# Decoder layer on eight cores: cross probabilities divided by their sums while they are turned, one distance matrix, smaller first loads, fp32 cross projections, a new order

## The chip, the cores and the metric

One Trainium2 chip, eight cores. Each core runs the same program on its own four of the 32 sequences; nothing passes between cores. The time is the device time of the slowest core, in microseconds (us).

## The reference

Per sequence: x is 112 x 256, the context 375 x 256, 16 heads of 16 channels, everything fp32.

```
q = x @ Wq + bq;  lat = gelu(x @ Wkd + bkd);  lat = lat[:, :64] + lat[:, 64:]
k, v = split(lat @ Wku + bku)
x = layernorm(x + softmax(causal(q k^T / 4)) v @ Wo + bo)                 # self attention

q = x @ xWq + xbq;  k, v = split(ctx @ xWkv + xbkv)
bias[h, i, j] = -slope[h] * |j - i - (375 - 112)|,  slope[h] = 2^(-(h+1)/2)
x = layernorm(x + softmax(q k^T / 4 + bias) v @ xWo + xbo)                # cross attention

probs = softmax(x @ router.T);  top 2 of 8 experts, weights = top / (sum(top) + 1e-6)
x = layernorm(x + sum over the two of weight * (x @ expert + prob))
```

## The kernel before

Each core holds its four batches (sequences) in SBUF and goes through self attention, cross attention and experts for each. Every engine's steps are written out in one list by hand, `for step, *at in (...): step(*at)`, so an engine does them in exactly this order, and steps of different batches and stages are interleaved: while cross attention of batch 0 runs, self attention of batch 3 is still going on, and the experts of batch 0 begin before cross attention of batch 3 is through. Semaphores link the engines. Eight PSUM banks are given out by a table (`BANKS`); TensorE waits in `take` until the last user of a bank has read it.

*Loads.* All DMAs are issued by SyncE (SP) in one list. Constants come as `columns` (biases, latent weights and the identity matrix `eye`), the weights, the causal mask, and `alibi`, 16 matrices of 112 x 375, one per head, in four parts. The turned x comes in two loads of two batches each (`xT`), the turned context in one load per batch into `ctx_sb`. Steps `after` make SP wait for an earlier load before it issues the next.

*Self attention.* Latent, queries and keys are computed on TensorE for a pair of batches at once (L373, L423), values for a batch (L431). The scores go by rows strips of 32 (`place`), four heads per bank (L442). VectorE adds the mask and takes the maximum (L861), GpSimd subtracts it (L1124), ScalarE takes the exponential (L688), TensorE turns the probabilities (L452, a transpose against `eye`), ScalarE or VectorE copies them out ("take", chosen by `TAKEN_SELF`). The weighted sum (L463) has values with a column of ones beside them, so that the sum of the probabilities comes out as row 16 of each head. `heads_turned` (L367) turns the result to have queries on the partitions, VectorE divides by the sum (`normalised`, L878 and L881), `turned` (L361) turns it back, and it is projected (L373).

*Cross attention.* Keys and values of a batch are projected from the context in three products of fp32r parts, hi x lo, lo x hi and hi x hi (`split_products`, L380); the parts of the context are made by GpSimd (`ctx_hi`, `ctx_rest`, L1132 and L1136), those of the weights by ScalarE and VectorE (`kv_hi`, `kv_rest`). The queries are projected in fp32 (L373). Queries and keys are split again on GpSimd (L1142, L1145), and the scores of a quad of four heads are three such products per head (L522). For each head VectorE adds the head's alibi matrix, scales, and takes the maximum (`max_cross`, L923), ScalarE takes the exponential (L740). Then TensorE turns a quad's probabilities in three chunks of keys, four transposes each (`turned_cross`, L533), 48 such groups in all; ScalarE or VectorE takes them (`TAKEN_CROSS`), and `weighted_cross` (L546) multiplies with the values and ones. The rest, `out_cross_turned`, `att_cross`, `att_cross_turned` and `out_cross`, is as for self attention. There are three buffers of probabilities of a quad, and two of turned ones.

*Experts.* All eight experts are computed for every row in fp32r parts (L380, two experts side by side), and VectorE adds them with coefficients (L1014), which are zero but for the chosen two. The last step is the layernorm and the store.

## Time and profile before

| | |
|---|---|
| median of 3 runs | 151.83 us (150.48 to 151.97) |
| the profiled execution, device time | 149.79 us |
| its span on the slowest core (core 4), first to last instruction | 148.0 us |
| spans of the eight cores | 144.4 to 148.0 us |
| busy TensorE matmul / weight load | 134.9 us (91%) / 108.9 us (74%) |
| busy VectorE / ScalarE / GpSimd | 109.3 / 92.7 / 76.4 us |
| matmul instructions | 1498 |
| bytes moved by DMA | 10.29 MB |

The times of instructions come from the one profiled execution, so a sum made from them stands against its 149.79 us, not against the median. TensorE's matmuls are pipelined: the busy time of one begins before that of the one before it has ended, so what a group costs the engine is read from the start of it to the start of the next, or from the pieces of the chain.

### The profile page before, as it was taken

Reading aid. Unit: us, or ns where it says so; the run is one execution under the profiler, and the core shown is the slowest. Engines: PE = TensorE matmul, PEld = TensorE weight load, DVE = VectorE, ACT = ScalarE, POOL = GpSimd, SP = SyncE. Lnnn points to the kernel's source line nnn. Section 1 sums busy time; section 2 is a strip of 40 time slices with the busy share of each in tenths; the row PEclk is TensorE's granted clock in tenths of the full one; section 3 lists DMA queues with packets and bytes.
Section 4 is the critical chain, followed back from the end, with each engine's and each line's share of the span. In section 5 each row is a group of like instructions: output and inputs, shape, how many; then the busy total and the mean of one; then the engine's idle time right before and its main releaser. Section 6 shows DMA issues by size and latency. Waiting matters only on the chain.

```text
span 148.0 us, 4271 instructions; the slowest of 8 cores (144.4 to 148.0 us)
## 1 busy us (share of the span) xinstructions
PE 134.9 (91%) x1498; PEld 108.9 (74%) x1498; DVE 109.3 (74%) x451; ACT 92.7 (63%) x209; POOL 76.4 (52%) x102
## 2 busy tenths in 40 slices
PE   6993999999989999999999999999999999799910
PEld 2483998679977688878889787788978777577700
DVE  1034563979499979678878867998997858999891
ACT  4123575846776999999999978989986331101000
POOL 8408939989999899814336944140031301330501
PEclk9998699999999999999999999999999999999995
DMA  4789899916900024400000000000000001001011
GB/s 125 169 256 290 200 237 246 239 33 149 267 9 2 18 93 146 142 0 4 0 4 2 4 0 2 4 0 4 0 7 0 0 4 31 0 0 31 2 31 31
DMA packets 4484, 10.29 MB, mean 70 GB/s; under 512 B 576, under 2 KB 2880, under 8 KB 4464
## 3 DMA queue, kind: packets, MB, share of 16 engines
q1 hardware_dynamic: 4464, 10.03, 25.1%
q8 instruction: 12, 0.20, 0.5%
q14 instruction: 8, 0.07, 0.1%
HBM read 9.57 MB, written 0.46 MB: 68 GB/s over the span
## 4 chain that ended last, share of the span: by engine, by line
PE 62%; DMA 13%; issue 10%; POOL 6%; DVE 4%; ACT 2%; SPq 2%; POOLq 0%; DVEq 0%
PE bank L380 16%; PE bank L533 15%; PE bank L373 8%; PE bank L546 8%; PE bank L522 7%; DMA xT<-in_x_turned_dram 6%; DMA w_stage<-in_w_staged_dram 4%; DMA wku<-in_w_keys_dram 3%; PE bank L452 3%; POOL probs_s L1124 2%; DVE probs_s L861 2%; PE bank L367 2%; PE bank L361 2%; POOL ctxT_lo L1136 1%; POOL rstd L1107 1%
## 5 line engine op out<-in xcount | busy, mean ns | idle before, releaser
L740 ACT ACTIVATE probs_x<-probs_x,nmax_x 112x375 f32<-112x375 f32 x64 | 35.7, 606 | 1.7 <-DVE nmax_x L923 1.7
L923 DVE CUSTOM_DVE_ANT_0 probs_x<-bank,alibi_sb 112x375 f32<-112x375 f32 x64 | 31.7, 544 | 5.1 <-PE bank L522 4.8
L533 PE MATMUL bank<-columns_sb,probs_x 112*128 112x112 f32 (+1 forms) x192 | 27.7, 269 | 0.0
L533 PEld LDWEIGHTS bank<-columns_sb,probs_x 112*128 112x128 f32 (+1 forms) x192 | 21.3, 155 | 5.2 <-issue 3.8
L653 ACT ACTIVATE probsT_x<-bank 128x448 f32<-128x448 f32 (+1 forms) x34 | 18.1, 542 | 5.9 <-PE bank L533 5.8
L1107 POOL TENSOR_TENSOR rstd<-veps,minus_half 112x1 f32<-112x1 f32 x12 | 6.8, 563 | 28.1 <-DVE veps L891 24.3
L1124 POOL TENSOR_TENSOR probs_s<-probs_s,nmax_s 112x448 f32<-112x448 f32 x16 | 15.7, 1000 | 3.6 <-DVE nmax_s L861 3.5
L861 DVE CUSTOM_DVE_ANT_0 probs_s<-bank,causal_sb 112x112 f32<-112x112 f32 x64 | 13.1, 267 | 3.1 <-PE bank L442 3.0
L380 PE MATMUL bank<-wexp_hi,x2T_lo 128*112 128x512 f32 x32 | 13.4, 417 | 0.0
L380 PE MATMUL bank<-wexp_lo,x2T_hi 128*112 128x512 f32 x32 | 12.6, 395 | 0.0
L380 PE MATMUL bank<-wexp_hi,x2T_hi 128*112 128x512 f32 x32 | 12.6, 394 | 0.0
L546 PE MATMUL bank<-probsT_x,v_x 128*32 128x112 f32 (+1 forms) x384 | 12.3, 263 | 0.0
L1101 POOL TENSOR_TENSOR wexp_lo<-w_stage,wexp_hi 128x1024 fp32r<-128x1024 f32 x4 | 9.6, 2388 | 3.3 <-ACT wexp_hi L650 3.1
L1014 DVE SCALAR_TENSOR_TENSOR acc<-bank,coefficients,acc 112x256 f32<-112x256 f32 x20 | 8.7, 478 | 2.5 <-PE bank L380 2.4
L546 PEld LDWEIGHTS bank<-probsT_x,v_x 128*32 128x32 f32 (+1 forms) x384 | 8.8, 110 | 2.2 <-issue 0.6
L937 DVE COPY probsT_x<-bank 128x448 f32<-128x448 f32 (+1 forms) x14 | 8.7, 619 | 2.2 <-PE bank L533 2.2
L452 PE MATMUL bank<-columns_sb,probs_s 112*112 112x112 f32 x64 | 9.1, 264 | 1.0 <-ACT probs_s L688 0.7
L688 ACT ACTIVATE probs_s<-probs_s 112x448 f32<-112x448 f32 x16 | 9.2, 576 | 0.0
L1172 POOL TENSOR_TENSOR sq<-exp 112x2 f32<-112x2 f32 x4 | 0.8, 194 | 15.9 <-DVE den L981 15.9
L452 PEld LDWEIGHTS bank<-columns_sb,probs_s 112*112 112x112 f32 x64 | 6.7, 133 | 2.8 <-ACT probs_s L688 2.1
L870 DVE COPY probsT_s<-bank 112x448 f32<-112x448 f32 x7 | 4.4, 624 | 5.7 <-PE bank L452 5.7
L837 DVE SCALAR_TENSOR_TENSOR q_s<-bank,columns_sb 128x448 f32<-128x448 f32 x4 | 2.5, 680 | 8.0 <-PE bank L373 8.0
(133 smaller groups left out, 335.3 us busy)
## 6 DMA issues: line engine op xcount, KB each, us to landing
alibi_sb<-in_alibi_dram SPq DMA_DIRECT2D x4, 656.2 KB, 10.9
w_stage<-in_w_staged_dram SPq DMA_DIRECT2D x4, 512.0 KB, 4.9
ctx_sb<-in_ctx_turned_dram SPq DMA_DIRECT2D x4, 375.0 KB, 4.7
w_outs_sb<-in_w_outs_dram SPq DMA_DIRECT2D x1, 768.0 KB, 10.2
w_stage<-in_w_kv_dram SPq DMA_DIRECT2D x1, 512.0 KB, 7.6
xT<-in_x_turned_dram SPq DMA_DIRECT2D x2, 224.0 KB, 5.8
x_in<-in_x_dram SPq DMA_DIRECT2D x4, 112.0 KB, 8.5
out_dram<-y SPq DMA_DIRECT2D x4, 112.0 KB, 1.9
```

What stands on the lines that cost most here:

```text
L373: mm = pe.matmul(dst, lhsT(g), rhs(g), start=(g == 0), stop=(g == HALF - 1))
L380: mm = pe.matmul(dst, lhsT(l, g), rhs(r, g), start=(g == 0 and l == 1), stop=(g == HALF - 1 and l + r == 0))
L452: mm = pe.transpose(dst[0:T, j * T:(j + 1) * T], probs_s[r][:, j * T:(j + 1) * T], eye_f[0:T, 0:T])
L522: mm = pe.matmul(dst[r][0:T, 0:EVEN_KEYS], q_parts[b % 2][a][row:row + STRIP, head, m, :], k_parts[b % 2][c][row:row + STRIP, m, :], start ...
L533: mm = pe.transpose(dst[0:kn, r * T:(r + 1) * T], probs_x[quad % 3][:, r, k0:k0 + kn], eye_f[0:T, 0:T])
L546: mm = pe.matmul(held["ot", b][row:row + STRIP, j * T:(j + 1) * T], v_x[b % 2][0:kn, c, m * HEADS // 2 + 2 * r + head, :], probsT_x[quad % ...
L653: return nc.scalar.activation(dst, src, ACT.Copy)
L740: nc.scalar.activation(probs_x[quad % 3][:, r, :], probs_x[quad % 3][:, r, :], ACT.Exp, bias=nmax_x[:, quad % 3, r:r + 1], scale=-1.0).the ...
L861: last = nc.vector.tensor_tensor_reduce(out=probs_s[r][:, j * T:(j + 1) * T], in0=held["ss", b, r][0:T, j * T:(j + 1) * T], in1=causal_sb[ ...
L923: nc.vector.tensor_tensor_reduce(out=probs_x[quad % 3][:, r, :], in0=held["sx", b, j, r][0:T, 0:KEYS], in1=alibi_sb[:, STRIPS * j + r, :], ...
L1101: nc.gpsimd.tensor_tensor(weights_parts(1, k), w_stage[k % 2][:], weights_parts(0, k).bitcast(F32), ALU.subtract).then_inc(s["weights_lo"], 1)
L1124: nc.gpsimd.tensor_tensor(lowered, lowered, least, ALU.subtract).then_inc(s["lowered_s_sb"], 1)
```

## The change

Six things, in one diff:

- *Division while turning.* The exponentials of cross attention also give their sums (`accum_out`). VectorE takes the reciprocals of a quad's four sums (`inverse_cross`), GpSimd multiplies the identity matrix with each of them (`scales_cross`), and `turned_cross` is no longer a transpose against the identity but an fp32 matmul against this diagonal, which turns and divides. The values have zeros beside them instead of ones, and each of two neighbouring heads adds its 32 columns into the same rows of the bank, so that the weighted sums of a batch are the turned attention. `out_cross_turned`, `att_cross` and the two turning steps of cross attention go.
- *One distance matrix.* Instead of 16 alibi matrices one matrix of distances is loaded; the slope of the head is the scale of VectorE's instruction, and the queries are divided by it (`xscale`), in four instructions instead of two.
- *First loads.* The identity becomes a load of its own, later; the turned x comes as batch 0, batch 1, and batches 2 and 3 (`UNITS`), and latent, queries and keys of self attention go by these units; self values' weights load apart from keys'. SP has no `after` steps any more. Context loads alternate between two buffers and wait for the projections of two batches before.
- *fp32 cross projections.* `keys_cross` and `values_cross` are plain fp32 matmuls of the context and weights as loaded; `ctx_hi`, `ctx_rest`, `kv_hi`, `kv_rest` go.
- *Warm-up.* Nine instead of eight matmuls, and a filling of three instead of two.
- *Order.* New lists for all engines, new banks, a new split of the takes (self: 5 instead of 7 on VectorE of 16; cross: 20 instead of 14 of 48).

```diff
-TAKEN_SELF = "vavaavvaavavaaav"
-TAKEN_CROSS = "aavaaaaaaaaaavaaavvavvavaaaavaaavvavvvaavaaaaaaa"
+TAKEN_SELF = "avaavvaavavaaaaa"
+TAKEN_CROSS = "vvvvvaavvavvavaaaavaaaaavvvvaavavaavvavaaaaaaaaa"
+UNITS = ((0,), (1,), (2, 3))
...
+            def load_distance():
+                const("distance", distance_sb[:], distance)
...
             def load_ctx(b):
-                since(sp, s["ctxT_lo"], b)
-                sp.dma_start(ctx_sb[:, :, 0:KEYS], ctx_turned[b]).then_inc(ctx_loaded, 16)
+                since(sp, s["kx_mm"], (b - 1) * HALF)
+                since(sp, s["vx_mm"], (b - 1) * NC)
+                sp.dma_start(ctxT[b % 2][:], ctx_turned[b]).then_inc(ctx_loaded[b % 2], 16)
...
-                (load_columns,), (load_xT, 0), (load_keys,), (after, "columns"), (load_queries,), (load_causal,),
-                (after, "xT"), (load_ctx, 0), (load_kv,), (after, "keys"), (load_xT, 1), (load_outs,),
-                (load_bias_rows,), (load_x, 0), (load_ctx, 1), (load_alibi, 0), (load_x, 1), (load_alibi, 1),
-                (load_alibi, 2), (load_x, 2), (load_alibi, 3), (load_ctx, 2), (load_x, 3), (stage_weights, 0),
-                (stage_weights, 1), (load_ctx, 3), (stage_weights, 2), (stage_weights, 3), (store, 0), (store, 1),
-                (store, 2), (store, 3),
+                (load_columns,), (load_xT, 0), (load_queries,), (load_keys,), (load_causal,), (load_xT, 1),
+                (load_xT, 2), (load_values,), (load_eye,), (load_ctx, 0), (load_kv,), (load_outs,),
+                (load_bias_rows,), (load_x, 0), (load_distance,), (load_ctx, 1), (load_x, 1), (load_x, 2),
+                (stage_weights, 0), (load_ctx, 2), (load_x, 3), (stage_weights, 1), (load_ctx, 3),
+                (stage_weights, 2), (stage_weights, 3), (store, 0), (store, 1), (store, 2), (store, 3),
...
             def keys_cross(b, m):
...
-                split_products(dst[:, 0:EVEN_KEYS], lambda t, g: xwkv[t][:, g, m * P:(m + 1) * P],
-                               lambda t, g: ctxT[t][:, g, :]).then_inc(s["kx_mm"], 1)
+                contracted(dst[:, 0:KEYS], lambda g: xwkv[:, g, m * P:(m + 1) * P], lambda g: ctxT[b % 2][:, g, :])\
+                    .then_inc(s["kx_mm"], 1)
...
             def turned_cross(b, j, c):
+
                 quad = b * QUADS + j
                 pe.wait_ge(s["probs_x_sb"], (quad + 1) * STRIPS)
+                pe.wait_ge(s["scales_x_sb"], quad + 1)
                 k0, kn = CHUNKS[c]
                 dst = take(("tx", b, j, c), *taken_by("x", quad * NC + c))
                 for r in range(STRIPS):
-                    mm = pe.transpose(dst[0:kn, r * T:(r + 1) * T], probs_x[quad % 3][:, r, k0:k0 + kn],
-                                      eye_f[0:T, 0:T])
+                    mm = pe.matmul(dst[0:kn, r * T:(r + 1) * T], probs_x[quad % 3][:, r, k0:k0 + kn],
+                                   scales_x_sb[quad % 2][:, r * T:(r + 1) * T], start=True, stop=True)
                 mm.then_inc(s["turned_x_mm"], 1)
...
             def weighted_cross(b, j):
...
-                        mm = pe.matmul(held["ot", b][row:row + STRIP, j * T:(j + 1) * T],
-                                       v_x[b % 2][0:kn, c, m * HEADS // 2 + 2 * r + head, :],
+                        mm = pe.matmul(held["ot", b][row:row + STRIP, m * T:(m + 1) * T],
+                                       own_values(v_x[b % 2][0:kn, c], m, r, head),
                                        probsT_x[quad % 2][0:kn, c, r * T:(r + 1) * T],
-                                       start=(c == 0), stop=(c == NC - 1))
+                                       start=(head == 0 and c == 0), stop=(head == 1 and c == NC - 1))
...
                 nc.scalar.activation(probs_x[quad % 3][:, r, :], probs_x[quad % 3][:, r, :], ACT.Exp,
-                                     bias=nmax_x[:, quad % 3, r:r + 1], scale=-1.0).then_inc(s["probs_x_sb"], 1)
+                                     bias=nmax_x[:, quad % 3, r:r + 1], scale=-1.0,
+                                     accum_out=sums_x[:, quad % 3, r:r + 1]).then_inc(s["probs_x_sb"], 1)
...
-            def out_cross(b):
+            def att_cross_turned(b):
                 act.wait_ge(s["pv_x_mm"], (b + 1) * QUADS)
-                since(act, s["otr_x_mm"], b)
-                copied(o_x[:], held["ot", b][:, 0:QCOLS]).then_inc(s["o_x_sb"], 1)
...
+                for h in range(2):
+                    for m in range(HALF):
+                        at = h * HALF + m
+                        last = nc.vector.tensor_scalar(q_x[:, h, m, :], held["qx", b][:, m * T:(m + 1) * T],
+                                                       xbq_col[:, m:m + 1], xscale_col[:, at:at + 1],
+                                                       ALU.add, ALU.mult)
...
+            def inverse_cross(b, j):
+                quad = b * QUADS + j
+                dve.wait_ge(s["probs_x_sb"], (quad + 1) * STRIPS)
+                nc.vector.reciprocal(rsum_x[:, quad % 3, :], sums_x[:, quad % 3, :]).then_inc(s["rsum_x_sb"], 1)
...
                 nc.vector.tensor_tensor_reduce(
                     out=probs_x[quad % 3][:, r, :], in0=held["sx", b, j, r][0:T, 0:KEYS],
-                    in1=alibi_sb[:, STRIPS * j + r, :], scale=-SCALE, scalar=TOP, op0=ALU.add, op1=ALU.min,
+                    in1=distance_sb[:], scale=-SLOPES[head_of(*place(j, r))], scalar=TOP, op0=ALU.add, op1=ALU.min,
                     accum_out=nmax_x[:, quad % 3, r:r + 1]).then_inc(s["lowered_x_sb"], 1)
...
+            def scales_cross(b, j):
+
+                quad = b * QUADS + j
+                if quad == 0:
+                    awaited(pool, "eye")
+                pool.wait_ge(s["rsum_x_sb"], quad + 1)
+                since(pool, s["turned_x_mm"], (quad - 1) * NC)
+                nc.gpsimd.tensor_tensor(scales_x_sb[quad % 2][:].rearrange("p (h k) -> p h k", k=T),
+                                        eye_f[0:T, 0:T].unsqueeze(1).broadcast_to([T, QUADS, T]),
+                                        rsum_x[:, quad % 3, :].unsqueeze(2).broadcast_to([T, QUADS, T]), ALU.mult)\
+                    .then_inc(s["scales_x_sb"], 1)
```

## Rows read from the trace of the kernel before

**Rows 1.** Busy time by stage, core 4: us, each engine, PEclk, DMA share, GB/s

```profile
0.00:12.00 12.00, 10.10 (x62) 6.32 (x62) 1.71 (x3) 3.27 (x7) 5.53 (x15) 1.00 0.70 193
12.00:24.00 12.00, 9.63 (x59) 9.04 (x56) 6.95 (x37) 7.33 (x14) 9.23 (x10) 0.86 0.90 238
24.00:60.00 36.00, 34.74 (x475) 29.05 (x474) 29.44 (x159) 27.61 (x61) 33.57 (x36) 1.00 0.43 114
60.00:120.00 60.00, 60.00 (x796) 49.23 (x794) 48.40 (x175) 51.30 (x116) 22.38 (x30) 1.00 0.03 9
```

**Rows 2.** The chain that ended last, by line, share of the span

```profile
PE bank L380 16%; PE bank L533 15%; PE bank L373 8%; PE bank L546 8%; PE bank L522 7%; DMA xT<-in_x_turned_dram 6%; DMA w_stage<-in_w_staged_dram 4%; DMA wku<-in_w_keys_dram 3%; PE bank L452 3%; POOL probs_s L1124 2%; DVE probs_s L861 2%; PE bank L367 2%; PE bank L361 2%; POOL ctxT_lo L1136 1%; POOL rstd L1107 1%
```

**Rows 3.** Pieces of that chain, 50 to 110 us: start us, us, what

```profile
52.03 1.05 PE bank L380 x6
...
53.08 0.39 PE bank L533 x4
...
58.78 0.54 PE bank L533 x4
...
59.31 0.44 PE bank L367 x4
...
97.45 0.72 PE bank L380 x6
...
106.50 0.19 PE bank L361 x2
...
108.38 0.86 PE bank L373 x4
```

**Rows 4.** Timeline of TensorE, 71.2 to 72.9 us: start us, us, instruction

```profile
71.22 1.11 PE L373 MATMUL bank<-x1T,w_outs_sb 128*128 128x112 f32 x8
72.17 0.58 PE L533 MATMUL bank<-columns_sb,probs_x 112*119 112x112 f32 x4
72.68 0.43 PE L522 MATMUL bank<-k_x_hi,q_x_lo 32*112 32x376 f32 x4
```

**Rows 5.** Timeline of TensorE, 7 to 20 us

```profile
7.42 1.78 PE L373 MATMUL bank<-xT,wq 128*128 128x224 f32 x8 [0.30 <-DMA wq<-in_w_queries_dram]
...
9.03 0.92 PE L423 MATMUL bank<-latT,wku 128*128 128x224 f32 x4
...
11.03 1.05 PE L442 MATMUL bank<-k_s,q_s 32*112 32x112 f32 x32 [0.21 <-ACT k_s L661]
...
14.45 1.86 PE L373 MATMUL bank<-xT,columns_sb 128*128 128x224 f32 x4 [2.37 <-DMA xT<-in_x_turned_dram]
...
19.03 0.55 PE L452 MATMUL bank<-columns_sb,probs_s 112*112 112x112 f32 x4
```

**Rows 6.** Groups on ScalarE by form: count, busy us, mean ns, idle before

```profile
L653 ACT ACTIVATE probsT_x<-bank 128x448 f32<-128x448 f32 x24 | 13.0, 542 | 3.8 <-PE bank L533 3.6
...
L688 ACT ACT_TABLE_LOAD x1 | 1.3, 1283 | 0.0
...
L771 ACT ACTIVATION_READ_ACCUMULATOR exps<-logits,ntop 112x1 f32 x4 | 0.8, 193 | 0.0
```

**Rows 7.** Groups on VectorE and GpSimd by form

```profile
L861 DVE CUSTOM_DVE_ANT_0 probs_s<-bank,causal_sb 112x112 f32<-112x112 f32 x64 | 13.1, 267 | 3.1 <-PE bank L442 3.0
...
L878 DVE RECIPROCAL rsum_x<-bank 112x16 f32<-112x16 f32 x4 | 1.0, 256 | 0.5 <-PE bank L367 0.5
...
L1124 POOL TENSOR_TENSOR probs_s<-probs_s,nmax_s 112x448 f32<-112x448 f32 x16 | 15.7, 1000 | 3.6 <-DVE nmax_s L861 3.5
...
L1136 POOL TENSOR_TENSOR ctxT_lo<-ctx_sb,ctxT_hi 128x752 fp32r<-128x752 f32 x4 | 7.1, 1787 | 0.2
```

**Rows 8.** Timeline of all engines, 127 to 146 us

```profile
127.00 1.09 PE L373 MATMUL bank<-w_outs_sb,attT_x 128*112 128x256 f32 x4 [0.78 <-ACT attT_x L661]
...
140.81 0.39 PE L380 MATMUL bank<-wexp_hi,x2T_hi 128*112 128x512 f32 x1
...
145.31 0.41 DVE L896 TENSOR_SCALAR y<-y,mv,rstd 112x256 f32<-112x256 f32 x1 [0.67 <-POOL rstd L1107]
```

More of the change, by code:

```diff
@@ new lines @@
+    ("wo_x", 3): 7, ("x1T", 0): 1, ("x1T", 1): 1, ("x1T", 2): 2, ("x1T", 3): 3, ("x2T", 0): 0, ("x2T", 1): 3,
+    ("x2T", 2): 3, ("x2T", 3): 0,
+}
+TAKEN_SELF = "avaavvaavavaaaaa"
+TAKEN_CROSS = "vvvvvaavvavvavaaaavaaaaavvvvaavavaavvavaaaaaaaaa"
+CONSTANTS = ("columns", "eye", "queries", "keys", "values", "causal", "kv", "outs", "bias_rows",
+             "distance")
+UNITS = ((0,), (1,), (2, 3))
+COLUMNS = {"bkd": 1, "bq": 2 * HALF, "bk": HALF, "bv": HALF, "xbq": HALF, "xscale": 2 * HALF, "xbk": HALF, "xbv": HALF,
@@ L180, in decoder_kernel @@
         x2 = [sb(f"x2_{p}", [T, C]) for p in range(2)]
+        x2T = [split(f"x2T{p}", [P, HALF, T]) for p in range(2)]
         top8 = sb("top8", [T, 8])
@@ L268, in all_taken, with unit, head_of @@
             since(eng, s[f"taken_{kind}_dve"], taken_count(kind, "v", n))
+        def unit(b):
+            u = [b in batches for batches in UNITS].index(True)
+            at = (b - UNITS[u][0]) * T
+            return u, slice(at, at + T)
+        def head_of(m, row, head):
+            return m * HEADS // 2 + row // D + head
         def place(j, r):
@@ L918, in max_cross @@
                 quad = b * QUADS + j
-                if b == 0 and r == 0:
-                    awaited(dve, f"alibi{j}")
+                if quad + r == 0:
+                    awaited(dve, "distance")
                 dve.wait_ge(s["scores_x_mm"], quad * STRIPS + r + 1)
@@ L1206, in shape_constants @@
     import numpy as np
-    slopes = np.asarray([2.0 ** (-8.0 * (h + 1) / HEADS) for h in range(HEADS)], np.float32)
+    slopes = np.asarray(SLOPES, np.float32)
     q = np.arange(T)
@@ L1215, in shape_constants @@
         "causal": causal,
-        "alibi": np.stack([-slopes[h] * far / np.float32(SCALE) for h in heads], axis=1),
+        "distance": -far,
         "channels": np.concatenate([np.arange(h * D, (h + 1) * D) for h in heads]),
+        "xscale": np.stack([np.where(np.arange(P) // D % 2 == h,
+                                     np.float32(SCALE) / slopes[m * HEADS // 2 + np.arange(P) // STRIP * 2 + h], 0)
+                            for h in range(2) for m in range(HALF)], axis=1).astype(np.float32),
         "own": np.stack([(np.arange(P) // D % 2 == h) for h in range(2)], axis=1).astype(np.float32),
```

544 lines of the change are left out of this document (260 added, 284 removed), and 64 rows, old and new, of the table BANKS.

## The prediction

> **What bounds the kernel now.** The page shows core 4, the slowest, with a span of 148.0 us; the profiled execution took 149.79 us, so 1.8 us lie outside the span, and the median of the three runs (151.83) is 2.0 above it. I read the busy time by stage first [rows 1]: from 24 us on TensorE's matmul rows are busy for 34.7 of 36 us, then 60.00 of 60. ScalarE, VectorE and GpSimd are busy too, but none of them without gaps. A busy TensorE is a weak sign, since its matmuls overlap, so I went to the chain of work that ended last [rows 2, 3]: from 50 us on it is TensorE's own instructions one behind the other, piece against piece, with no other engine in between; transposes of the cross probabilities (L533) alone are 15% of the span, 22.2 us for 48 groups, 0.46 us a group. The only waits of TensorE that count are at the start and at one place near the end: it stands 2.37 us before 14.45 us for the second load of the turned x, and reaches the first transpose of self probabilities at 19.03 us [rows 5]; at 127.00 us it has stood 0.78 us for the attention of the last batch [rows 8]. After TensorE's last matmul (140.81 us) comes a fixed rest, the last weighted sums and the layernorm, up to the normalisation at 145.31 us and the store [rows 8]. So the time is: start until TensorE is full, plus TensorE's work, plus that rest of some 7 us. An edit is worth what it changes in the first two.
>
> **The change part by part.** TensorE first; pieces of the chain are time on the path, so I count in them, not in busy times.
>
> *Turned probabilities, now with the inverse sums.* The transpose becomes a true fp32 matmul of the same stationary operand (112 rows, 128 columns) against a 112-column diagonal. The trace tells the two apart by count: L533 has four instructions for its four transposes, while four fp32 matmuls written in one step (the queries of cross attention, also 112 columns) are eight instructions, and take from 71.22 to 72.17 us, 0.95; the next group of four transposes takes from 72.17 to 72.68 [rows 4]. So 192 instructions become 384. What is one of the new ones worth? Lower bound: the step of a transpose, 0.39 us for four ahead of a full-height matmul [rows 3], so 0.78 for eight, and the 0.07 by which the mean group (0.46) lies above 0.39, because a change to small tiles follows many of them (0.54 ahead of such a change [rows 3]), is paid once as before: 0.85 us, 0.39 more than now. Upper bound: the 0.95 of the eight [rows 4] and the same 0.07, so 0.56 more. The stationary operand is the one that the transposes already load, so I stay near the lower end: 0.43 more. Times 48: +20.6 us (18.7 to 26.9). A gain is excluded, since each group issues twice the instructions over the same columns. Nothing hides it: the chain holds TensorE alone there.
>
> The Trainium skill (Perfetto Trace Analysis, section Transposes) says to use transpose for a logical transpose and not a standard matmul, because transposes skip the arithmetic; it speaks against this part, and the trace agrees so far as its counts show two instructions for a matmul against one for a transpose [rows 4]. The Trainium skill (FP8 and Floating Point Precision, section TensorE Precision Notes) gives a true fp32 matmul four passes through the array; 112 columns in four passes at 2.4 GHz would be, as an estimate, 0.75 us for a group and would make this term +13.9 in place of +20.6 us and the whole 161.8 us. The trace doesn't agree in full: its group took 0.95 us [rows 4], and I go by that row.
>
> *fp32 cross projections.* Keys: six matmuls of split parts take 1.05 us [rows 3]; two fp32 matmuls of 375 columns are four instructions. Four fp32 instructions of 256 columns take 0.86 [rows 3], 0.84 ns a column, so 1.26 us: +0.2, eight times, +1.7. Values: 0.72 becomes 0.86 [rows 3]: +0.14, twelve times, +1.7. A switch included in the old pieces may be included in the new as well; I take +3 (2.2 to 3.4). What it frees is elsewhere: GpSimd's splitting of the context (1.79 us a batch [rows 7], and its cast), one conversion of weights on ScalarE and one on VectorE.
>
> *What leaves TensorE.* The values are accumulated in the right rows, so the turning of the heads (0.44 us, four times) and of the attention (0.19, four times) go [rows 3]: -2.5 us. The weighted sums keep their 12 matmuls per quad.
>
> *Self projections in units of one, one and two batches.* The first pair's 16 instructions take 0.20 us each (eight from 7.42 to 9.03 [rows 5]); as 32 instructions of half the columns at 0.119 [rows 4] they take 3.8 instead of 3.2: +0.6.
>
> Sum on TensorE: 20.6 + 3 - 2.5 + 0.6 = +21.7 us.
>
> *Start.* Smaller first loads, without waits of SP between them, should bring the queries' weights and the second batch's x before TensorE asks for them, and kv, which no longer needs splitting, as well. Today the scores start at 11.03 us and the transposes 8.0 us later [rows 5], because GpSimd does two context steps first, and ScalarE's table switch waits for the late second load. Scores of 1.05 us [rows 5], four maxima of 0.20, GpSimd's 1.0 [rows 7], a table load of 1.28 [rows 6] and, as my estimate, 0.8 for exponential and handoffs are 4.9 us; with scores at 9.6 (weights 1.4 us earlier, an estimate) the first transpose starts at 14.5 us: 4.5 earlier. The keys and values of units 1 and 2 (some 1.6 us of TensorE) are then not yet done: 2.9 remain. The stretch from 12 to 24 us, now at a mean granted clock of 0.86 [rows 1] behind the 2.37 us wait, should run at 1.00: 0.14 times 12 is 1.7 more. I take -4.5 us for the sum of 4.6 (0 to -6.5). The queue of DMAs: SP now waits for the projections of batch 0 before it loads context 2, and behind it stand x 3 and the expert weights 1 to 3; ScalarE needs weights 1 some ten steps later, the experts far later. Covered; if not, ScalarE stands for one landing.
>
> *End.* The last batch's attention goes from the weighted sums by one ScalarE step to its projection, so the 0.78 us wait should shrink: -0.5 (0 to -0.8).
>
> *Beside the path.* Each of the 64 exponentials on ScalarE gets a read of its accumulator, 193 ns by the router's [rows 6]: up to +12.3 us, while the four copies of heads, the weight conversion and, on balance, four takes, all of 0.54 but the conversion [rows 6], move away or vanish, so about +7 net on 92.7 us. VectorE gets 16 reciprocals (0.25 each [rows 7]), four takes on balance, loses the attention's division and a conversion: about +3 on 109. GpSimd gets 16 diagonals of the size of its self subtraction (1.0 us each [rows 7]) and loses as much in context splitting. TensorE's stage grows by 20 us, so all three have more room per quad than now: I cost them at nothing on the path, and what they cost if not is the first rival. One distance matrix instead of sixteen removes 15 of 16 such loads; the slopes move into an immediate and the queries' scale, same instruction count on VectorE in the maxima: nothing.
>
> Net: 21.7 - 4.5 - 0.5 = +16.7 us. From 149.8 for the profiled execution to 166.5, and from the median of 151.83 to 168.5.
>
> **Rivals.** *TensorE is kept waiting for the diagonals.* The turn of a quad now waits, behind its last exponential, for a read (0.19), a reciprocal (0.25) that stands in VectorE's queue, and a 1.0 us step that stands in GpSimd's, where a weight step may be ahead of it. With handoffs that is 1.6 us more latency. For it: ScalarE is already busy 51.3 of 60 us in the middle stage [rows 1]. Against it: three buffers of probabilities, and TensorE has 5 us or more of work per quad. If a quarter of the latency shows, 0.4 us for each of 16 quads, +6.4: 175 us.
>
> *The order gives back far more than the start.* New banks and a new order could remove gaps I can't see in the chain. Against it: from 50 us on the only one is that of 0.78 us. Only the stage before could give, 24 to 50 us, perhaps 5: 158 to 163 us.
>
> *Faster: a matmul with a diagonal costs what a transpose costs.* If the group stayed at 0.46 us (both bounded by the loading of the stationary operand, and the second pass hidden), the sum would be 3 - 2.5 + 0.6 - 5 = -4: 148 us. It decides from below 0.08 us more per group. Against it: the doubled count and the 0.95 us for eight [rows 4].
>
> **How the numbers follow.** The forecast's case (163 to 174) 0.70, waiting for diagonals (to 181) 0.16, a larger gain by the order 0.07, faster by the rival's cause 0.05, a balance of several at no change 0.02. The ends of the terms add to +11 and +28; leaving out what is beyond the two sides, the range is 162 to 177. Within 1% of before is what a measurement of this kernel can't tell from no change: faster 0.05, same 0.02, slower 0.93.
>
> **What would show it.** Right: L533's successor has 384 instructions and a group of it takes 0.85 to 0.95 us in the chain, which stays TensorE's from 50 us on; four fp32 instructions in 1.26 and 0.86 us for keys and values; first transpose of self probabilities near 14.5 us; some 7 us behind the last matmul. Wrong: groups of 0.5 us; waits of the turning matmuls for GpSimd's diagonals of several us in sum; a TensorE that stands between 15 and 50 us.

## The result and the profile after

The changed kernel takes 170.82 us (median of four runs, 169.09 to 171.27), against 151.84 us (150.48 to 151.97) for the kernel before on the same chip: a ratio of 1.131 [1.125, 1.137], slower by 19.0 us where 16.7 had been forecast. Its profiled execution took 170.52 us against 149.79, so 20.7 us lie between the two traces that are compared here. The slowest core is core 2 with a span of 168.7 us. Some executions of several kernels here fall into a slower state, in which cores of a die run at a mean granted clock of 0.81 to 0.83; the ratios, with their 95% intervals in brackets, compare executions outside that state, and the medians take in all.

The page first: busy engines, and the chain of work that ended last, by engine and by line.

```profile
PE 157.7 (93%) x1644; PEld 128.6 (76%) x1644; DVE 115.7 (69%) x472; ACT 96.9 (57%) x267; POOL 80.2 (48%) x109
...
PE 79%; issue 8%; DVE 5%; DMA 3%; POOL 2%; ACT 1%; SPq 0%; POOLq 0%; DVEq 0%
```

Then the busy time by stage, core 2 (columns as in [rows 1], which these answer to).

```profile
12.00:24.00 12.00, 11.06 (x124) 9.50 (x123) 7.63 (x56) 9.52 (x22) 6.95 (x9) 1.00 0.65 176
24.00:60.00 36.00, 34.20 (x355) 26.50 (x354) 27.00 (x112) 24.50 (x66) 26.65 (x32) 0.95 0.21 70
60.00:120.00 60.00, 60.00 (x712) 51.25 (x714) 42.95 (x166) 42.55 (x122) 30.32 (x36) 1.00 0.01 2
```

TensorE is as full as before, 60.00 of 60 us in the middle, and the three other engines are less busy there than they were: ScalarE 42.55 against 51.30 us, VectorE 42.95 against 48.40. The work for the other engines is spread over a longer time; none of them has taken over. Whatever the change costs in this stage has to be in TensorE's own work, so the next view is its pieces of the chain (start us, us, what), which answer to [rows 2, 3]. The chain is TensorE's alone from 47.5 to 148.1 us; from 42.95 to 47.4 us it runs mostly over VectorE's cross maxima (L937), a take and a normalisation. The whole chain by line gives L555, the turning matmul, 27.1% of 168.7 us, 45.7 us, where L533 had 22.2.

```profile
26.14 1.28 PE bank L384 x4
...
84.15 0.88 PE bank L555 x8
85.03 0.87 PE bank L384 x4
85.90 0.83 PE bank L555 x8
86.73 0.70 PE bank L542 x8
...
88.67 0.71 PE bank L573 x24
89.39 1.07 PE bank L555 x8
90.46 0.89 PE bank L384 x8
...
93.16 1.01 PE bank L555 x8
```

A group has eight instructions now instead of four. It takes 0.88 us for a chunk of 128 keys and 0.83 for the one of 119 where the work just before it has stationary operands of full size (L384), and 1.07 and 1.01 where it follows small tiles, that is stationary operands of 32 columns (L573) or 32 rows (L542). On average it is 45.7 / 48 = 0.95 us against 0.46. That is +23.5 us, more than the whole difference; the rest of the kernel became 2.8 us shorter.

Where the rest moved is in TensorE's timeline (start us, us, instruction, idle before and its releaser; [rows 5] and [rows 8] are the lines of before):

```profile
14.12 0.57 PE L468 MATMUL bank<-eye_sb,probs_s 112*112 112x112 f32 x4 [0.94 <-ACT probs_s L705]
...
27.73 1.05 PE L456 MATMUL bank<-k_s,q_s 32*112 32x112 f32 x32
30.34 0.39 PE L372 MATMUL bank<-eye_sb,x 112*128 112x112 f32 x2 [1.55 <-issue]
...
32.12 1.89 PE L384 MATMUL bank<-x1T,w_outs_sb 128*128 128x112 f32 x8
...
52.08 1.15 PE L384 MATMUL bank<-x1T,w_outs_sb 128*128 128x112 f32 x8
...
161.69 0.40 PE L391 MATMUL bank<-wexp_hi,x2T_hi 128*112 128x512 f32 x1
...
165.95 0.41 DVE L902 TENSOR_SCALAR y<-y,mv,rstd 112x256 f32<-112x256 f32 x1 [0.67 <-POOL rstd L1118]
```

The 2.37 us wait for the turned x is gone and the first transpose of self probabilities starts at 14.12 us, 4.9 us earlier than before. But TensorE now stands 1.55 us before 30.34 us, and behind it the same eight instructions take 1.89 us that take 1.15 at 52.08 us. Behind its last expert matmul at 161.69 us stand the same 7 us as before.

The profile puts the stand down to nothing ("issue"), but the kernel says what the matmul at 30.34 us (`x1_turned`) waits for: the normalised x of batch 0, which VectorE writes in L902. In the timeline of all engines:

```profile
27.75 2.35 POOL L1112 TENSOR_TENSOR wexp_lo<-w_stage,wexp_hi 128x1024 fp32r<-128x1024 f32 x1
27.76 2.48 DVE L902 TENSOR_SCALAR x<-y,mv,rstd 112x256 f32<-112x256 f32 x1 [0.67 <-POOL rstd L1118]
```

That normalisation ends at 30.24 us, 0.1 us before TensorE starts again, and takes 2.48 us where the same line and shape take 0.41 at 165.95 us. GpSimd splits expert weights (L1112) in just this time. Whether the one slows the other isn't tested, but the slow instruction and the stand of 1.55 us are in the profiled execution of every kernel below that keeps the new order.

The slow stretch behind the stand, with the 1.89 us at 32.12 us in it, is not on every core. Two cores of the same execution in the list of cores, with span and mean granted clock:

```profile
core 2: 168.7 us, clock 0.979
...
core 5: 167.0 us, clock 0.991
```

The stage from 24 to 36 us, of core 2 in the first row and of core 5 in the second:

```profile
24.00:36.00 12.00, 10.45 (x106) 8.34 (x105) 8.76 (x43) 5.70 (x13) 7.96 (x9) 0.86 0.01 1
...
24.00:36.00 12.00, 10.45 (x115) 8.20 (x114) 9.92 (x45) 6.90 (x17) 8.37 (x10) 1.00 0.01 1
```

On core 5 TensorE stands the same 1.55 us, and the granted clock stays 1.00. Of the eight cores four (0, 1, 2, 4) have a mean of 0.86 in this stretch, so part of it at 1.2 GHz, and they are the four longest, 167.9 to 168.7 us; the four at 1.00 take 166.4 to 167.0. The execution of 169.09 us, with all cores at means of 0.988 to 0.996, ends at 166.5 to 167.2 us on every core. In the kernel before it was core 4 alone in the stretch from 12 to 24 us, behind its 2.37 us wait [rows 1, 5], and it too was the slowest of its eight. But there core 1 had a mean of 0.86 from 0 to 12 us, behind a wait of 1.72 us, and ended at 146.4 us, before cores 2 and 5 (147.4 and 147.0), whose clock fell in neither stretch.

At last what the forecast held to be hidden. The groups of the new steps (count, busy us, mean ns, idle before):

```profile
L1137 POOL TENSOR_TENSOR scales_x<-eye_sb,rsum_x 112x448 f32<-112x448 f32 x16 | 15.2, 950 | 29.1 <-DVE rsum_x L889 28.0
...
L753 ACT ACTIVATION_READ_ACCUMULATOR probs_x<-probs_x,nmax_x 112x1 f32 x64 | 12.3, 192 | 0.0
```

And the waits (us in total, times, longest), GpSimd's for the sums and then TensorE's:

```profile
POOL scales_x L1137 <- DVE rsum_x L889: 28.0, 9, 6.6
...
PE bank L372 <- issue: 1.6, 1, 1.6
...
PE bank L555 <- DVE nmax_x L937: 0.2, 1, 0.2
```

GpSimd waits for the inverse sums 28 us in all, which costs nothing: TensorE has no wait for a diagonal. Its one wait at L555 is 0.2 us, put down to VectorE.

### The profile page after: what moved, and what is told of

It is laid out like the page before. It is cut to its first block, busy times and chain, and to the rows that moved or that the text cites. A ratio compares the mean times of both kernels' runs of the same rounds, so it can differ in the third digit from the quotient of the medians.

```text
span 168.7 us, 4634 instructions; the slowest of 8 cores (166.4 to 168.7 us)
## 1 busy us (share of the span) xinstructions
PE 157.7 (93%) x1644; PEld 128.6 (76%) x1644; DVE 115.7 (69%) x472; ACT 96.9 (57%) x267; POOL 80.2 (48%) x109
## 4 chain that ended last, share of the span: by engine, by line
PE 79%; issue 8%; DVE 5%; DMA 3%; POOL 2%; ACT 1%; SPq 0%; POOLq 0%; DVEq 0%
PE bank L555 27%; PE bank L384 20%; PE bank L573 7%; PE bank L542 6%; PE bank L391 6%; PE bank L468 3%; DMA wq<-in_w_queries_dram 3%; PE bank L456 2%; PE bank L479 2%; DVE probs_x L937 2%; PE bank L372 1%; PE bank L378 1%; PE bank L445 1%; PE bank L436 1%; ACT L705 1%
## 5 line engine op out<-in xcount | busy, mean ns | idle before, releaser
L555 PEld LDWEIGHTS bank<-scales_x,probs_x 112*128 112x128 f32 (+1 forms) x384 | 46.6, 189 | 6.2 <-issue 2.6
L555 PE MATMUL bank<-scales_x,probs_x 112*128 112x112 f32 (+1 forms) x384 | 51.1, 277 | 0.2 <-DVE nmax_x L937 0.2
L937 DVE CUSTOM_DVE_ANT_0 probs_x<-bank,distance_sb 112x375 f32<-112x375 f32 x64 | 32.2, 542 | 6.7 <-PE bank L542 6.1
L1137 POOL TENSOR_TENSOR scales_x<-eye_sb,rsum_x 112x448 f32<-112x448 f32 x16 | 15.2, 950 | 29.1 <-DVE rsum_x L889 28.0
L947 DVE COPY probsT_x<-bank 128x448 f32<-128x448 f32 (+1 forms) x20 | 12.5, 623 | 11.3 <-PE bank L555 11.2
L384 PE MATMUL bank<-xwkv,ctxT 128*128 128x256 f32 (+1 forms) x48 | 12.7, 388 | 0.0
L753 ACT ACTIVATION_READ_ACCUMULATOR probs_x<-probs_x,nmax_x 112x1 f32 x64 | 12.3, 192 | 0.0
L573 PE MATMUL bank<-probsT_x,v_x 128*32 128x112 f32 (+1 forms) x384 | 12.1, 262 | 0.0
L384 PE MATMUL bank<-ctxT,xwkv 128*128 128x375 f32 x32 | 11.9, 495 | 0.0
L573 PEld LDWEIGHTS bank<-probsT_x,v_x 128*32 128x32 f32 (+1 forms) x384 | 8.8, 110 | 2.1 <-issue 1.0
L468 PE MATMUL bank<-eye_sb,probs_s 112*112 112x112 f32 x64 | 9.0, 262 | 0.9 <-ACT probs_s L705 0.9
L1112 POOL TENSOR_TENSOR wexp_lo<-w_stage,wexp_hi 128x1024 fp32r<-128x1024 f32 x4 | 9.4, 2362 | 0.2
L468 PEld LDWEIGHTS bank<-eye_sb,probs_s 112*112 112x112 f32 x64 | 6.9, 134 | 3.3 <-issue 2.4
```

The costliest lines, as they stand in the source:

```text
L384: mm = pe.matmul(dst, lhsT(g), rhs(g), start=(g == 0), stop=(g == HALF - 1))
L468: mm = pe.transpose(dst[0:T, j * T:(j + 1) * T], probs_s[r][:, j * T:(j + 1) * T], eye_f[0:T, 0:T])
L555: mm = pe.matmul(dst[0:kn, r * T:(r + 1) * T], probs_x[quad % 3][:, r, k0:k0 + kn], scales_x_sb[quad % 2][:, r * T:(r + 1) * T], start=Tru ...
L573: mm = pe.matmul(held["ot", b][row:row + STRIP, m * T:(m + 1) * T], own_values(v_x[b % 2][0:kn, c], m, r, head), probsT_x[quad % 2][0:kn, ...
L753: nc.scalar.activation(probs_x[quad % 3][:, r, :], probs_x[quad % 3][:, r, :], ACT.Exp, bias=nmax_x[:, quad % 3, r:r + 1], scale=-1.0, acc ...
L937: nc.vector.tensor_tensor_reduce(out=probs_x[quad % 3][:, r, :], in0=held["sx", b, j, r][0:T, 0:KEYS], in1=distance_sb[:], scale=-SLOPES[h ...
```

## The experiments

The chain says that the turning matmul is the whole loss. The first four runs test that, in both directions, and the first rival with it. Where a run is compared with before, it is with that kernel's runs on the same chip.

**The matmul turned back into a transpose, in the changed kernel.**

```diff
-  mm = pe.matmul(dst[0:kn, r * T:(r + 1) * T], probs_x[quad % 3][:, r, k0:k0 + kn],
-                 scales_x_sb[quad % 2][:, r * T:(r + 1) * T], start=True, stop=True)
+  mm = pe.transpose(dst[0:kn, r * T:(r + 1) * T], probs_x[quad % 3][:, r, k0:k0 + kn],
+                    eye_f[0:T, 0:T])
```

> The changed kernel with one edit: the cross probabilities are turned by transposes against the identity again; the diagonals are still made and waited for, but not used, so the division by the sums is left out. My account (the doubled matmuls on TensorE's path are the loss): 192 instructions less, 48 groups of 0.46 instead of 0.95 us, so 23 us less than the changed kernel, 147 to 149 us, below the kernel before. Rival (TensorE waits for the diagonals): the waits stay, so at most a third of the 19 us comes back, about 165 us.

Measured: 148.35 us (147.01 to 149.29), ratio to before 0.984 [0.979, 0.990]. One call changed, and 22.5 us of the 170.82 are gone. The kernel leaves out the division, so it isn't one that could be used; it prices the matmul. The engines on its page:

```profile
PE 134.3 (92%) x1452; PEld 104.3 (72%) x1452; DVE 113.2 (78%) x472; ACT 94.9 (65%) x267; POOL 79.9 (55%) x109
```

And pieces of its chain:

```profile
89.08 0.53 PE bank L555 x4
89.62 0.88 PE bank L384 x4
90.50 0.41 PE bank L555 x4
...
92.14 0.87 PE bank L384 x4
93.01 0.39 PE bank L555 x4
```

There are 192 instructions fewer, and PE busy falls by 23.4 us. Behind full-size work a group of four takes 0.39 us with 128 keys (93.01 us) and 0.41 with 119 (90.50), behind small tiles 0.53. Everything else of the change is still in this kernel, the diagonals and the wait for them included: together it is worth 1.6% of 150.75 us, 2.4 us faster. In this execution no core's clock fell between 12 and 36 us, though TensorE again stands 1.55 us there, and the spans lie within 144.5 to 145.4 us; in other executions of this kernel cores with a mean of 0.978 to 0.983 end at 146.2 to 147.4 us.

**The same edit the other way round, in the kernel before.**

```diff
-  mm = pe.transpose(dst[0:kn, r * T:(r + 1) * T], probs_x[quad % 3][:, r, k0:k0 + kn],
-                    eye_f[0:T, 0:T])
+  mm = pe.matmul(dst[0:kn, r * T:(r + 1) * T], probs_x[quad % 3][:, r, k0:k0 + kn],
+                 eye_f[0:T, 0:T], start=True, stop=True)
```

> The kernel before with one edit: the 192 transposes of cross probabilities are fp32 matmuls against the identity, with the same result. My account: 48 groups of 0.95 instead of 0.46 us, +23 us on 151.8, 173 to 176 us. Rival (the loss of the changed kernel came mostly from its new order and the other parts): +10 us or less, up to 162.

Measured: 174.87 us, ratio 1.165 [1.152, 1.177], +24.1 us. Two groups of its chain:

```profile
81.00 0.83 PE bank L533 x8
81.83 0.70 PE bank L522 x11
82.53 1.07 PE bank L533 x8
```

The same 0.83 and 1.07 as in the changed kernel. So the price belongs to the operation and not to the diagonals, the new order or the new banks.

**No diagonals: the matmul against a constant identity, without the reciprocals, the diagonals and the wait.**

```diff
   pe.wait_ge(s["probs_x_sb"], (quad + 1) * STRIPS)
-  pe.wait_ge(s["scales_x_sb"], quad + 1)
...
-                 scales_x_sb[quad % 2][:, r * T:(r + 1) * T], start=True, stop=True)
+                 eye_f[0:T, 0:T], start=True, stop=True)
...
-  (inverse_cross, 0, 0), (take_self, 2, 2), (norm_self, 1), (max_cross, 0, 2, 0),
+  (take_self, 2, 2), (norm_self, 1), (max_cross, 0, 2, 0),
...
-  (bias_x, 3), (lower_self, 2, 3), (bias_x1, 0), (keys_parts, 1, 0), (scales_cross, 0, 0),
+  (bias_x, 3), (lower_self, 2, 3), (bias_x1, 0), (keys_parts, 1, 0),
```

> The changed kernel with fp32 matmuls against the constant identity: no reciprocals, no diagonals, no wait for them; the division is left out, the doubled matmuls stay. My account: TensorE is still alone on the path, so within 1% of the changed kernel, 169.5 to 171. Rival (waits for the diagonals): several us less, 164 to 167.

Measured: 171.16 us, ratio 1.138 [1.125, 1.152]. Sixteen reciprocals and 16 diagonals of 0.95 us are gone (the division is left out), and no time with them. The first rival, a TensorE that waits for diagonals, has nothing to stand on.

**As that, and without the sums that ScalarE reads out.**

```diff
-  bias=nmax_x[:, quad % 3, r:r + 1], scale=-1.0,
-  accum_out=sums_x[:, quad % 3, r:r + 1]).then_inc(s["probs_x_sb"], 1)
+  bias=nmax_x[:, quad % 3, r:r + 1], scale=-1.0).then_inc(s["probs_x_sb"], 1)
```

> The kernel with matmuls against the identity and without diagonals, where the exponentials of cross attention give no sums either (64 reads of the accumulator on ScalarE, 192 ns each, are gone); the division is left out. My account: ScalarE has slack beside TensorE, so no change from the kernel with sums, within 1% of it, 169 to 171. Rival (ScalarE's 12 us count): some of the 12 us come back, 160 to 166.

Measured: 170.77 us, ratio 1.138 [1.127, 1.149]. The 64 reads cost nothing either. ScalarE's busy time falls from 96.9 to 91.6 us, by 0.08 us for each read, though each has a row of 192 ns.

**Can the same be computed without the matmul's price?** Three ways. First the old one: whole heads accumulated, turned, divided and turned again, put into the new order, with everything else of the change kept (the diff is of the changed kernel; the steps were added to the lists of all engines by hand).

```diff
-  mm = pe.matmul(dst[0:kn, r * T:(r + 1) * T], probs_x[quad % 3][:, r, k0:k0 + kn],
-                 scales_x_sb[quad % 2][:, r * T:(r + 1) * T], start=True, stop=True)
+  mm = pe.transpose(dst[0:kn, r * T:(r + 1) * T], probs_x[quad % 3][:, r, k0:k0 + kn],
+                    eye_f[0:T, 0:T])
...
+  def out_cross_turned(b):
+      pe.wait_ge(s["o_x_sb"], b + 1)
+      heads_turned(take(("otr_x", b), s["att_x_sb"], b + 1), o_x).then_inc(s["otr_x_mm"], 1)
+
+  def att_cross_turned(b):
+      pe.wait_ge(s["att_x_sb"], b + 1)
+      turned(take(("atr_x", b), s["attT_x_sb"], b + 1), att_x).then_inc(s["atr_x_mm"], 1)
```

> Everything of the change but the division while turning: transposes against the identity, ones beside the values, and the turning and dividing of the kernel before (out_cross_turned, att_cross, att_cross_turned) put back into the new order; computes the reference. My account: the transposed variant without division took 148.4, and the turning of heads and attention adds 4 x (0.44 + 0.19) = 2.5 us to TensorE; 150 to 151.5, equal to the kernel before within 1%. Rival (removing the sums, reciprocals and diagonals from the other engines gives something too): 147 to 149.

Measured: 160.9 us, ratio 1.070 [1.063, 1.077]: the expectation was missed by 10 us. Waits of TensorE in it, by releaser:

```profile
PE bank L391 <- DVE acc L946: 1.9, 2, 1.7
...
PE bank L372 <- DVE nmax_x L862: 1.3, 1, 1.3
PE bank L384 <- DVE att_x L831: 1.1, 1, 1.1
...
PE bank L378 <- ACT o_x L631: 0.8, 1, 0.8
```

These are waits that neither the changed kernel nor the first experiment has, 5.1 us of them here, for steps that I put in by hand (`att_x`, `o_x`) or, it seems, whose neighbours they pushed back. The clock has a share too: the spans of this execution go from 156.1 us (core 4, mean clock 0.987) to 159.2 (core 3, 0.966), some 3 us. With the 2.5 us of the turns that is 10.6 of the 12.5 us above the first experiment; the rest stays open. The run suggests that the written order has no room for late steps; it doesn't say what the old normalisation costs in an order made for it, which the kernel before shows.

**Second: GpSimd multiplies the exponentials themselves, and TensorE transposes.**

```diff
-  since(pool, s["turned_x_mm"], (quad - 1) * NC)
-  nc.gpsimd.tensor_tensor(scales_x_sb[quad % 2][:].rearrange("p (h k) -> p h k", k=T),
-                          eye_f[0:T, 0:T].unsqueeze(1).broadcast_to([T, QUADS, T]),
-                          rsum_x[:, quad % 3, :].unsqueeze(2).broadcast_to([T, QUADS, T]), ALU.mult)\
+  nc.gpsimd.tensor_tensor(probs_x[quad % 3][:], probs_x[quad % 3][:],
+                          rsum_x[:, quad % 3, :].unsqueeze(2).broadcast_to([T, QUADS, KEYS]), ALU.mult)\
```

(and the turning matmul a transpose again, as in the first experiment)

> The changed kernel, but GpSimd multiplies a quad's exponentials (112 x 1500) in place by the inverse sums, and TensorE turns them by transposes; computes the reference. My account: TensorE's work is that of the transposed variant (148.4); GpSimd's step takes 0.95 x 1500 / 448 = 3.2 us instead of 0.95, 36 us more on 80, which still leaves it idle time: 148 to 151. Rival (the longer step keeps TensorE waiting, in the stage up to 60 us above all, where GpSimd is busiest): 155 to 165.

Measured: 167.31 us, ratio 1.113 [1.107, 1.120]. From its page, the chain by engine and the step's group:

```profile
PE 38%; issue 18%; POOL 17%; DVE 12%; ACT 9%; DMA 3%; SPq 0%; POOLq 0%; DVEq 0%
...
L1136 POOL TENSOR_TENSOR probs_x<-probs_x,rsum_x 112x1500 f32<-112x1500 f32 x16 | 43.3, 2707 | 12.5 <-DVE rsum_x L889 12.5
```

The stage from 60 to 120 us:

```profile
60.00:120.00 60.00, 51.67 (x575) 40.07 (x577) 46.11 (x162) 41.03 (x121) 47.00 (x36) 0.89 0.01 2
```

The waits of GpSimd for the sums, and of TensorE's loads of stationary operands:

```profile
POOL probs_x L1136 <- DVE rsum_x L889: 12.5, 7, 3.8
...
PEld bank L555 <- ACT probs_x L753: 7.7, 11, 1.7
```

Here the rival's mechanism is real. The step is 2.71 us where the diagonal is 0.95; GpSimd is busy 47.00 of 60 us where it was busy 30.32; TensorE falls to 51.67 of 60 and to a mean granted clock of 0.89. The spans of the eight cores are 162.0 to 166.6 us. (The wait named is for ScalarE's exponentials; since the step also waits for GpSimd's product, which comes behind them, I take it for that: a wait for several semaphores is put down to one of them.) The longer step also holds up what stands behind it in GpSimd's list: ScalarE waits 4.8 us for GpSimd's self subtractions (0.5 in the changed kernel), VectorE 4.5 us for the inverse deviations of the layernorms (1.1), TensorE 3.8 us for self probabilities (0.9). How much of the loss is the latency of a quad and how much GpSimd's queue, this run doesn't separate.

**Third: the same diagonals, but in a single instruction.** ScalarE writes its exponentials, and GpSimd its diagonals, as fp32r, the 32-bit type in which the trace has one instruction for a matmul; the probabilities are rounded by it.

```diff
+  exps_x = [sb(f"exps_x{p}", [T, STRIPS, EVEN_KEYS], F32R) for p in range(3)]
...
-  scales_x_sb = [sb(f"scales_x{p}", [T, QCOLS]) for p in range(2)]
+  scales_x_sb = [sb(f"scales_x{p}", [T, QCOLS], F32R) for p in range(2)]
...
-      mm = pe.matmul(dst[0:kn, r * T:(r + 1) * T], probs_x[quad % 3][:, r, k0:k0 + kn],
+      mm = pe.matmul(dst[0:kn, r * T:(r + 1) * T], exps_x[quad % 3][:, r, k0:k0 + kn],
...
-  nc.scalar.activation(probs_x[quad % 3][:, r, :], probs_x[quad % 3][:, r, :], ACT.Exp,
+  nc.scalar.activation(exps_x[quad % 3][:, r, 0:KEYS], probs_x[quad % 3][:, r, :], ACT.Exp,
```

> The changed kernel with the exponentials and the diagonals written as fp32r (exponentials to buffers of their own), so that the turning matmul is one instruction; the probabilities are rounded on the way. My account: 192 instructions, 0.39 to 0.54 us a group as a transpose: 147 to 150. Rival (a one-pass matmul with 112 columns isn't cheaper than a two-pass one, since the loading of the stationary operand sets its time): 160 to 171.

Measured: 149.74 us, ratio 0.987 [0.978, 0.997]. Of its chain:

```profile
89.40 0.58 PE bank L556 x4
...
92.20 0.37 PE bank L556 x4
...
93.86 0.91 PE bank L385 x4
94.77 0.39 PE bank L556 x4
```

Four instructions. With 128 keys they take 0.39 us behind full-size work (94.77) and 0.58 behind small tiles, where the transposes take 0.39 and 0.53; with 119 keys 0.37 (92.20) against 0.41. The full-size fp32 work between the groups takes 0.91 to 0.92 us here and 0.87 to 0.88 there. So at this size a single-instruction matmul with a diagonal costs a transpose and at most some 0.05 us a group more. This version divides while turning, as the change does. It is some 21 us faster than the changed kernel, and faster than the kernel before by 0.3 to 2.2%, a small gain at most, for which it gives up some precision of the probabilities.

**What the parts that should gain are worth.** In the kernel before, the order of the loads alone:

```diff
-  (load_columns,), (load_xT, 0), (load_keys,), (after, "columns"), (load_queries,), (load_causal,),
-  (after, "xT"), (load_ctx, 0), (load_kv,), (after, "keys"), (load_xT, 1), (load_outs,),
+  (load_columns,), (load_xT, 0), (load_queries,), (load_keys,), (load_causal,),
+  (load_xT, 1), (load_ctx, 0), (load_kv,), (load_outs,),
```

> The kernel before with one edit in the list of DMAs: SP waits for no landing before it issues the first loads, the queries' weights come before the keys', and the second pair's x is issued right behind the mask; computes the reference. My account of the start: the 2.37 us wait for the second pair's x and the stretch at a lower clock behind it go, 1 to 4 us less, 148 to 151 against 151.8. Rival (the stage up to 47 us is set by softmax latency and GpSimd, not by these loads): no change within 1%.

Measured: ratio 0.989 [0.981, 0.997], so some 1.7 us. TensorE's timeline:

```profile
11.67 1.02 PE L373 MATMUL bank<-xT,columns_sb 128*128 128x224 f32 x4
...
16.39 0.60 PE L452 MATMUL bank<-columns_sb,probs_s 112*112 112x112 f32 x4 [0.80 <-ACT probs_s L688]
```

The 2.37 us wait is gone, the first self transpose comes 2.6 us earlier, and this core's granted clock is 1.00 from the start to 60 us. The 2.6 us compare the slowest cores; over all eight the first self transpose starts at 15.92 to 19.03 us before and at 15.49 to 16.39 here, on the mean 1.7 us earlier (13.86 to 14.65 in the changed kernel, 3.2 us earlier).

**In the kernel before, the cross projections in fp32 alone,** without the splitting of context and weights (timed twice; the ratio is from the second timing). Of the diff, the keys; values, buffers and lists follow it.

```diff
-  split_products(dst[:, 0:EVEN_KEYS], lambda t, g: xwkv[t][:, g, m * P:(m + 1) * P],
-                 lambda t, g: ctxT[t][:, g, :]).then_inc(s["kx_mm"], 1)
+  contracted(dst[:, 0:KEYS], lambda g: xwkv[:, g, m * P:(m + 1) * P], lambda g: ctxT[b % 2][:, g, :])\
+      .then_inc(s["kx_mm"], 1)
```

> The kernel before with fp32 cross projections alone: no split of context and weights, two context buffers as in the changed kernel; its order is kept; computes the reference. My account: 8 x 0.2 + 12 x 0.14 = 3.4 us more on TensorE, of which GpSimd's freed 10 us in the early stage give back 1 to 3: 151 to 154. Rival (GpSimd is what bounds the stage up to 50 us, and the projections are no loss): 147 to 150.

> The kernel before with fp32 cross projections alone, once more, since the first timing gave too few undisturbed runs to compare; its profiled span was 149.7 against 148.0. Terms: +3.4 us on TensorE, 1 to 3 back: 152 to 154. Rival (GpSimd's relief outweighs it): 150 or less.

Measured: ratio 1.008 [0.994, 1.022], the profiled executions 151.47 and 150.77 us. The forecast's +3 us and nothing at all both lie within it. The pieces of its chain are 1.28 us for keys and 0.88 for values, as in the changed kernel.

**The self projections in pairs of batches again,** in the first experiment's kernel.

```diff
-UNITS = ((0,), (1,), (2, 3))
+UNITS = ((0, 1), (2, 3))
```

> The changed kernel with transposes (148.4 us) and with the self projections by pairs of batches again instead of units of one, one and two; the division is left out as there. If smaller first loads are worth what I gave the start: the first scores wait for a load twice as large and come 0.5 to 1 us later, 148.5 to 150. Rival (fewer and longer matmuls are worth the 0.6 us of TensorE, the load isn't late): 147.5 to 148.

Measured: ratio to before 0.993 [0.984, 1.001], against 0.984 [0.979, 0.990] without this edit. It points to the smaller units being worth a microsecond, but the intervals overlap: not settled.

## Why the prediction was right, and where its terms were off

*The bound and the main term.* The forecast rested on a TensorE without gaps from 50 us on and on eight instructions for four, and both stand. Between the two traces it was 4.0 us short (+16.7 against +20.7): 2.9 in this term, and 1.1 in all others together. The term was +20.6 us; the chain gives +23.5, taking it out of the changed kernel -22.5, putting it into the kernel before +24.1. So it was mis-sized by 2 to 3 us, 0.49 us a group where 0.43 was taken, within the 18.7 to 26.9 given. The choice was wrong in its reason: I stayed near the lower bound, twice the transpose's step of 0.098 us, because the stationary operand was the same. The true step is 0.110 us for 128 of its columns (0.88 / 8) and 0.104 for 119, and the queries' eight, with other operands of the same width, take the same 0.89 at 90.46. Had I weighed both bounds alike (0.39 and 0.56 a group), I would have had 0.48.

*What a group costs beside it.* I wrote that a transpose group takes 0.39 us ahead of a full-height matmul and 0.54 ahead of a change to small tiles. The two pieces that I read say the opposite: the group at 53.08 us [rows 3] follows full-size work (L380), is followed by small tiles (L522) and takes 0.39; the one at 58.78 follows small tiles (L546), is followed by full-size work (L367) and takes 0.54. Pieces of the chain, which go from end to end, put the whole price of a switch on the group that follows the small tiles. Starts divide it. In TensorE's timeline of the changed kernel:

```profile
85.73 0.99 PE L555 MATMUL bank<-scales_x,probs_x 112*119 112x112 f32 x8
86.66 0.43 PE L542 MATMUL bank<-k_x_hi,q_x_lo 32*112 32x376 f32 x4
...
108.48 0.99 PE L555 MATMUL bank<-scales_x,probs_x 112*119 112x112 f32 x8
109.31 1.03 PE L384 MATMUL bank<-xwkv,ctxT 128*119 128x256 f32 x4
```

From start to start such a group takes 0.83 us between full-size neighbours, 0.93 ahead of small tiles, and 1.02 with small tiles on both sides (93.08 to 94.10 us). As the ends of matmuls are modelled, the sum is firm and on which side the time passes is not. The conclusion, that the switch is paid once per group in either form, holds: 1.07 - 0.88 = 0.19 us with eight instructions, 0.54 - 0.39 = 0.15 with four.

*The two rules.* The whole advantage of a transpose over an fp32 matmul here is 22 to 24 us in 150, which bears out the advice of the Trainium skill (Perfetto Trace Analysis, section Transposes) to use transpose for a logical transpose; the fp32r kernel bounds it, since there a matmul with half the instructions, and no transpose, gains nearly as much. By the four passes of the Trainium skill (FP8 and Floating Point Precision, section TensorE Precision Notes) a group was, as an estimate, 0.75 us; measured are 0.83 and 0.88 behind full-size work, 11 and 18% more, and with the switch to small tiles the mean is 0.95. The rows show where the rest comes from: four instructions with 256 or 375 moving columns (0.87 and 1.28 us) cost 0.85 ns a column, eight with 112 cost 0.98 (0.88 / 896). At 112 the moving side alone no longer sets the step; the columns of the stationary operand do count, as 0.83 against 0.88 us says.

*All other terms* were to give back 3.9 us: +3 for the projections, -2.5 for the turns that leave, +0.6 for the units, -4.5 and -0.5 for start and end. Together they gave 2.4 us, by the first experiment's ratio, or 2.8 by the chain. One by one:

- fp32 projections: pieces of 1.28 and 0.88 us against 1.26 and 0.86 forecast. By pieces that is 8 x 0.23 + 12 x 0.16 = +3.8 us, above the 3.4 at which the range of this term ended; alone in the kernel before it measured +1.2 us with an interval from -0.9 to +3.3. Whether relieving GpSimd pays part of it back stays open.
- start: the first self transpose was forecast for 14.5 us and came at 14.12. Of the 4.9 us that it moved between the slowest cores (3.2 on the mean of all eight), the loads alone account for 2.6 (1.7) and, in time, for 1.7. The step that failed is the 1.7 us for the clock. It was not gained on the core that sets the time: a stand of 1.55 us at 28.79 us is followed there by the stretch that was to go away. Without the fall of the clock the cores end at 166.4 to 167.0 us, the slowest at 168.7: the same 1.7 us. "A TensorE that stands between 15 and 50 us" was one of the forecast's own signs of being wrong, and in this one place it came. The forecast priced the new order at nothing in that stretch; in it the normalisation of x came onto the path, with 2.48 us for an instruction that elsewhere takes 0.41.
- end: the 0.78 us wait [rows 8] is gone, as forecast, and the 7 us behind the last matmul stayed.

*Rivals.* Waiting for the diagonals: refuted by two runs for this step of 0.95 us; with a step of 2.71 us GpSimd does decide, by this wait and by its queue. An order that gives back far more: 2.4 us in all, no. A matmul with a diagonal that costs what a transpose costs: not in fp32, but nearly so in fp32r, and the kernel in which it holds takes 149.74 us where 148 was worked out. That the other engines' new work lies beside the path, costed at nothing, held: without reciprocals, diagonals and sums the time is the same.

## What to carry to other kernels

Where TensorE is the bound, folding an elementwise step into a transpose is free only if the matmul that replaces it takes no more instructions than the transpose took: count the instructions of each form in the trace, and price the new one by a row of the same type and moving width, not by the operation that it replaces. A GpSimd step that costs nothing at one microsecond per quad costs some 19 us here at nearly three (167.31 us against the 148.35 of the transposes alone), with the same three buffers: look at what waits behind it in its engine's list as well. And a forecast of a single stretch's clock needs all cores: the time is that of the slowest. In the profiled executions of the eight kernels with the new order the clock fell on 20 of 64 cores in the stretch of the 1.55 us stand, and in each execution where it fell those cores were the longest; in the kernel before a core with an earlier fall was not.

## What the hardware showed

- With a moving side of 112 columns the step of a true fp32 matmul follows the stationary operand's columns: 0.110 us with 128, 0.104 with 119. With 256 moving columns it doesn't: four instructions take 0.87 us with 112 stationary columns (79.81 us) and 0.87 to 0.88 with 128.
- Matmuls in fp32r, a single instruction each, with 112 moving and 128 stationary columns take 0.39 us for four behind full-size work, as transposes of fp32 do, and 0.58 against 0.53 behind small tiles.
- A group of turns beside small tiles costs 0.15 to 0.19 us more than one between full-size work. By ends all of it lies behind the small tiles; by starts half lies on either side.
- The same stand of 1.55 us left four cores at full clock and four with a mean of 0.86 in the 12 us around it, in one execution of one program; in one execution of another kernel with the same stand all eight stayed at 1.00.
- The same VectorE instruction over 112x256 took 0.41 us and, in the time of a 2.35 us GpSimd instruction, 2.48 us.
- ScalarE's read of its accumulator has a row of 192 ns but adds 0.08 us to the engine's busy time.
